# An expert layer whose products are taken from PSUM and summed in three passes, and a state scan whose rows come by DMA

### What does this kernel compute?

```python
# experts: per token a weight (comb) for each of 64 experts of 64 hidden units, and a shared one of 128
shared = jax.nn.silu(x @ sg_w.T) * (x @ su_w.T) @ sd_w.T
...
h = jax.nn.silu(jnp.einsum('th,eih->eti', x, eg_w)) * jnp.einsum('th,eih->eti', x, eu_w)
routed = jnp.einsum('eti,ehi,te->th', h, ed_w, comb)
return (shared + routed).reshape(B, S, H)

# scan: 256 channels (d), 16 states (s), one row of B and one of C per state, the same for all channels
B_ssm = ssm_in[..., 1:1 + d_state]
C_ssm = ssm_in[..., 1 + d_state:]
deltaB_u = delta[..., None] * B_ssm[:, :, None, :] * x_conv[..., None]
def step(h, inp):
    dA, dBu, c = inp
    h = dA * h + dBu
    y = jnp.einsum('bds,bs->bd', h, c)
    return (h, y)
```

### What does the change do?

In the expert stage, VectorE multiplies the activated gate by the up product straight from PSUM (`gated`, formerly GpSimd after a copy by ScalarE). After the token weight is multiplied in, ScalarE makes the rounded high half and GpSimd the low half, and the down product is `mm3` on halves, two steps later than before (LD 8, formerly 6). TensorE's order within a step becomes gate, weights, down, up. The low weights of gate and up, and both halves of the down weights, come in double-buffered chunks of seven steps; the down weights' halves are made and stored in the setup block. In the scan, the rows B and C are stored once a turn to DRAM and each is read back by a DMA broadcast to 128 partitions; formerly TensorE spread each row by a matmul and ScalarE copied it out of PSUM.

```diff
-        LC, LD = 5, 6
+        LC, LS, LD = 5, 6, 8
 # setup
+        for c in range(4):
+            r = NQK + 4 + c
+            jobs.append((raw_wd[c], "wd", pass_on(r)[:, 0:QUARTER], pass_on(r)[:, QUARTER:HALF], r))
...
+                    elif name == "wd":
+                        sp.wait_ge(s0["split_l"], n + 1)
+                        w = slice((r - NQK - 4) * QUARTER, (r - NQK - 3) * QUARTER)
+                        for dst, src in ((wd_high, high), (wd_low, low)):
+                            sp.dma_start(dst[:, w], src.bitcast(F32)).then_inc(stored[r], 16)
...
-                for r in range(NQK + 2):
+                for r in range(NQK + 8):
                     wait_stored(sp, r)
 # sync engine
+                    def load_row(s, c):
+                        if s == 0 and not c:
+                            sp.wait_ge(sem["rows_kept"], 1)
+                            sp.dma_start(bc_rows, rows_out).then_inc(sem["rows_stored"], 16)
+                            sp.wait_ge(sem["rows_stored"], 16)
+                            sp.wait_ge(sem["conv_done"], NI)
+                        if s >= 2:
+                            sp.wait_ge(sem["hc_done" if c else "dBu_done"], NI * (s - 1))
+                        row = (DS if c else 0) + s
+                        sp.dma_start((Cs if c else Bs)[:, s % 2, :], bc_rows[row:row + 1, :].broadcast_to([P, S]))\
+                            .then_inc(sem[("C_in" if c else "B_in") + str(s % 2)], 16)
...
+                        for c in range(2, -(-NJ // WCH)):
+                            load_gu(c)
+                            load_wd(c)
 # TensorE
-                    def spread(m):
-                        if m == 0:
-                            pe.wait_ge(sem["xs_done"], NI)
-                        else:
-                            pe.wait_ge(sem["spread_kept"], m)
-                        spread_row(m // 2 + (DS if m % 2 else 0)).then_inc(sem["spread_made"], 1)
...
-                        mm(bk[6][:, :], wd[:, j, :], hid[:, j % NHID, :], start=(j == 0), stop=(j == NJ - 1)).then_inc(sem["down_made"], 1)
+                        pe.wait_ge(sem["hid_h_done"], j + 1)
+                        pe.wait_ge(sem["hid_l_done"], j + 1)
+                        lo = slice(j % WCH * P, (j % WCH + 1) * P)
+                        mm3(bk[6][:, :], wd_hl[:, c % 2, 0, lo], wd_hl[:, c % 2, 1, lo], hid_h[:, j % NSPL, :], hid_l[:, j % NSPL, :],
+                            start=(j == 0), stop=(j == NJ - 1)).then_inc(sem["down_made"], 1)
...
                         if j:
-                            pe.wait_ge(sem["u_kept"], j)
+                            pe.wait_ge(sem["gated"], j)
...
                     def experts(t):
                         if t < NJ:
-                            gate_up(t)
+                            gate(t)
                         if 1 <= t - LC < NJ:
                             weights(t - LC)
                         if 0 <= t - LD < NJ:
                             down(t - LD)
+                        if t < NJ:
+                            up(t)
 # ScalarE
-                            ac(dst[:, s % 2, :], bk[5][:, :], ACT.Copy).then_inc(sem["spread_kept"], 1)
...
+                    def keep_high(j):
+                        act.wait_ge(sem["hid_done"], j) if j else act.wait_ge(sem["gated"], 1)
+                        if j >= NSPL:
+                            act.wait_ge(sem["down_made"], j - NSPL + 1)
+                        ac(hid_h[:, j % NSPL, :], hid[:, j % NHID, :], ACT.Copy).then_inc(sem["hid_h_done"], 1)
...
-                            ac(su, bk[2][:, :], ACT.Copy).then_inc(sem["u_kept"], 1)
 # VectorE
+                            V.tensor_copy(rows_out, bk[7][0:2 * DS, :]).then_inc(sem["rows_kept"], 1)
...
+                    def gated(j):
+                        dve.wait_ge(sem["silu_done"], j + 1)
+                        dve.wait_ge(sem["u_made"], j + 1)
+                        if j >= NHID:
+                            dve.wait_ge(sem["hid_l_done"], j - NHID + 1)
+                        V.tensor_tensor(hid[:, j % NHID, :], sg[:, j % 2, :], bk[2][:, :], ALU.mult).then_inc(sem["gated"], 1)
 # GpSimd
-                        Q.tensor_tensor(hid[:, j % NHID, :], sg[:, j % 2, :], su, ALU.mult).then_inc(sem["act1_done"], 1)
+                        Q.tensor_tensor(hid_l[:, j % NSPL, :], hid[:, j % NHID, :], hid_h[:, j % NSPL, :].bitcast(F32), ALU.subtract)\
+                            .then_inc(sem["hid_l_done"], 1)
```

More of the change, by code:

```diff
@@ L31 @@
 NHID = 8
-WUCH = 8
+NSPL = 3
 NJ = 1 + E // 2
@@ L103, in __init__ @@
                 lane.ve, lane.rstd = sb("ve_" + n, [P, NT]), sb("rstd_" + n, [P, NT])
+        with nc.sbuf_tensor("v", [P, NT * H * DK], F32) as v_words:
+            v = v_words[:, :].rearrange("p (a b) -> p a b", b=H * DK)
+        moe_r = sb("moe_r", [P, NT * H * DK], F32R)
         bk = [ctx.enter_context(nc.psum_tensor(f"bank{i}", [P, S], F32)) for i in range(8)]
         laneA, laneB = Lane("a", bk[4]), Lane("b", bk[5])
-        WORK, WORKR, WORKB, WORKBR = 12320 + 2 * S, 2048 + 4224 + S, 10246, S
+        WORK, WORKR, WORKB, WORKBR = 8224 + 2 * S, 6784, 10246, S
         spaces = {("A", F32): sb("work", [P, WORK]), ("A", F32R): sb("workr", [P, WORKR], F32R),
@@ L142, in layers_kernel @@
         o_raw, o_n = piece(S), piece(S)
[L144 to L147, removed]
+        WCH = 7
+        again("A", 0, 0)
+        gu_l = [[piece(WCH * P, dt=F32R) for _ in range(2)] for _ in range(2)]
+        hid_h, hid_l = piece(NSPL, S, dt=F32R), piece(NSPL, S, dt=F32R)
+        wd_hl = moe_r[:, 0:4 * WCH * P].rearrange("p (a b c) -> p a b c", b=2, c=WCH * P)
+        combT = moe_r[:, 4 * WCH * P:4 * WCH * P + S]
         sg = piece(2, S)
-        su = piece(S)
         hid = piece(NHID, S)
@@ L167, in layers_kernel @@
         Bs = spaces[("B", F32)][:, 0:NI * S].rearrange("p (a b) -> p a b", b=S)
+        rows_out = dBu[0:2 * DS, 0, :]
         dA, hc, hs = xs, ca, cb
@@ L179, in layers_kernel @@
         again("B")
-        raw_wg, raw_wu = piece(NJ * P), piece(NJ * P)
-        once = piece(NONCE)
+        HALF, QUARTER = NJ * P // 2, NJ * P // 4
+        raw_wg = piece(NJ * P)
+        once = v_words[:, 0:NONCE]
+        raw_wu = [v_words[:, NONCE:NONCE + HALF], piece(HALF)]
         raw_wv, raw_qk = piece(H * DK, lane="B"), piece(NP * 4 * P, lane="B")
         raw_win, raw_w1 = piece(2 * DI, lane="B"), piece(NJ2 * P, lane="B")
-        HALF = NJ * P // 2
+        raw_wd = [piece(QUARTER, lane="AB"[c < 3]) for c in range(4)]
         passing = [piece(HALF, dt=F32R) for _ in range(3)]
@@ L193, in layers_kernel @@
         wqk_split = nc.dram_tensor("wqk_split", (NP, P, 2, 4 * P), F32, kind="Internal").ap()
-        wg_low, wu_low = (nc.dram_tensor(n, (P, NJ * P), F32, kind="Internal").ap() for n in ("wg_low", "wu_low"))
+        wg_low, wu_low, wd_high, wd_low = (nc.dram_tensor(n, (P, NJ * P), F32, kind="Internal").ap()
+                                           for n in ("wg_low", "wu_low", "wd_high", "wd_low"))
+        bc_rows = nc.dram_tensor("bc_rows", (2 * DS, S), F32, kind="Internal").ap()
         flat = "p a b -> p (a b)"
@@ L208, in layers_kernel @@
         jobs += [(raw_win, "win", win_h[:, :], win_l[:, :], None), (raw_w1, "w1", w1_h[:, :], w1_l[:, :], None)]
-        for n, (name, raw, high) in enumerate((("wg", raw_wg, wg_h), ("wu", raw_wu, wu_h))):
+        for n, (name, raw, high) in enumerate((("wg", [raw_wg[:, 0:HALF], raw_wg[:, HALF:]], wg_h), ("wu", raw_wu, wu_h))):
             for c in range(2):
                 w, r = slice(c * HALF, c * HALF + HALF), NQK + 2 * n + c
-                jobs.append((raw[:, w], name, high[:, w], pass_on(r), r))
+                jobs.append((raw[c], name, high[:, w], pass_on(r), r))
+        for c in range(4):
+            r = NQK + 4 + c
+            jobs.append((raw_wd[c], "wd", pass_on(r)[:, 0:QUARTER], pass_on(r)[:, QUARTER:HALF], r))
         s0 = {n: ctx.enter_context(nc.semaphore(n)) for n in
-              ("small_in_", "once_in", "wv_in_", "qk_in_", "wo_in_", "win_in_", "w1_in_", "wg_in_", "wu_in_", "w2_in_",
+              ("small_in_", "once_in", "wv_in_", "qk_in_", "wo_in_", "win_in_", "w1_in_", "wg_in_", "wu_in_", "wd_in_", "w2_in_",
                "split_h", "split_l", "negA_done", "bv_made")}
-        stored = [ctx.enter_context(nc.semaphore(f"stored{r}")) for r in range(NQK + 4)]
+        stored = [ctx.enter_context(nc.semaphore(f"stored{r}")) for r in range(NQK + 8)]
         def wait_stored(eng, r):
-            eng.wait_ge(stored[r], 64 if r < NQK else 16)
+            eng.wait_ge(stored[r], 64 if r < NQK else 32 if r >= NQK + 4 else 16)
         with nc.Block() as block:
@@ L227, in _ @@
                                        (raw_win, win_in, "win_in_"), (raw_w1, w1_in, "w1_in_"), (raw_wg, wg_in, "wg_in_"),
-                                       (raw_wu, wu_in, "wu_in_"), (w2[:, :, :].rearrange(flat), w2_in, "w2_in_")):
```

(111 more changed lines are left out.)

43 lines of the change are left out of this document (11 added, 32 removed).

### What does the profiler show before the change?

One profiled execution on the slowest core, in us unless ns is written; L12 is line 12 of the kernel. 1 busy time (PEld: TensorE's weight loads), 2 busy tenths in 40 slices (PEclk: granted clock), 3 DMA queues, 4 the chain that ended last, 5 costly groups with the idle time before them and its releaser, 6 DMA issues. The chain is left out here.

```text
span 3035.5 us, 30755 instructions
## 1 busy us (share of the span) xinstructions
PE 2570.2 (85%) x9760; PEld 1410.9 (46%) x9760; DVE 1864.3 (61%) x3513; ACT 1342.4 (44%) x2832; POOL 934.0 (31%) x717
## 2 busy tenths in 40 slices
PE   3997989898988989888888988889898898889554
PEld 2554544454445544455444544455444554445212
DVE  3333468735795358844687357963597546874484
ACT  2343355443554345543554435543454335544331
POOL 0113334232342314333242323423142332424241
PEclk9898989898898989989898988989898898989755
DMA  6002000200002010020002000020100200010000
GB/s 267 28 15 82 22 21 15 75 15 32 21 15 75 12 36 22 9 81 26 21 15 66 24 32 21 15 75 12 36 22 8 82 26 21 15 54 32 4 0 4
DMA packets 34837, 110.25 MB, mean 36 GB/s; under 512 B 3168, under 2 KB 12384, under 8 KB 33760
## 3 DMA queue, kind: packets, MB, share of 16 engines
q1 hardware_dynamic: 34656, 108.08, 10.6%
HBM read 97.45 MB, written 10.62 MB: 36 GB/s over the span
## 5 line engine op out<-in xcount | busy, mean ns | idle before, releaser
L1314 POOL TENSOR_TENSOR work_b<-work_b 128x512 f32<-128x512 f32 x256 | 338.7, 1324 | 655.1 <-ACT work_b L807 364.8
L1346 POOL TENSOR_TENSOR work<-work 128x512 f32<-128x512 f32 x264 | 337.9, 1280 | 515.1 <-ACT work L919 486.9
L848 ACT ACTIVATE work<-bank,work 128x128 f32<-128x128 f32 (+3 forms) x512 | 266.5, 524 | 509.4 <-DVE work L1130 507.2
L571 PE MATMUL bank<-work 64*128 64x128 f32 (+3 forms) x1024 | 441.6, 513 | 27.4 <-ACT work L848 25.5
L1230 DVE TENSOR_TENSOR work<-work,bank 128x512 f32<-128x512 f32 x256 | 175.9, 687 | 452.9 <-PE bank L702 452.9
L1130 DVE TENSOR_REDUCE work<-bank 128x1 f32<-128x128 f32 (+3 forms) x512 | 234.0, 484 | 271.6 <-PE bank L572 268.9
L1029 DVE TENSOR_TENSOR_SCAN work_b<-work_b 128x512 f32<-128x512 f32 x256 | 331.2, 1294 | 40.9 <-ACT work_b L815 39.4
L403 PE MATMUL bank<-xT_h_a,workr 128*128 128x512 f32 x784 | 323.9, 413 | 0.0
L1322 POOL TENSOR_TENSOR work<-work 128x512 f32<-128x512 f32 x128 | 195.5, 1528 | 386.8 <-DVE work L1124 386.2
L915 ACT ACTIVATE work<-bank 128x512 f32<-128x512 f32 x264 | 157.5, 597 | 336.6 <-PE bank L403 336.4
L674 PE MATMUL bank<-work 128*128 128x512 f32 x528 | 296.3, 646 | 0.0
(11 more groups left out here) (206 smaller groups left out, 4287.2 us busy)
## 6 DMA issues: line engine op xcount, KB each, us to landing
workr<-wqk_split SPq DMA_DIRECT2D x64, 512.0 KB, 3.3
workr<-wg_low SPq DMA_DIRECT2D x24, 704.0 KB, 4.2
work<-in_wd SPq DMA_DIRECT2D x24, 704.0 KB, 4.2
workr<-wu_low SPq DMA_DIRECT2D x32, 512.0 KB, 3.6
wqk_split<-workr SPq DMA_DIRECT2D x16, 256.0 KB, 11.0
work<-in_wg SPq DMA_DIRECT2D x1, 2112.0 KB, 16.5
work<-in_wu SPq DMA_DIRECT2D x1, 2112.0 KB, 21.5
wg_low<-workr SPq DMA_DIRECT2D x2, 1056.0 KB, 4.1
```

The lines of the kernel that those rows point to most:

```text
L571: mm(o, q_rot[r, p % 2, rows], k_rot[r, p % 2, 0:N], start=True, stop=False)
L848: ac(prob[:, n % 2, PROB_OFF[qb]:PROB_OFF[qb] + N], o[:, c0:c0 + N], ACT.Exp, bias=nmax[:, un % 8:un % 8 + 1], accum_out=rsum[:, un % 8:un ...
L1314: Q.tensor_tensor(dBu[:, m % 2, :], du[:, i, :], Bs[:, s % 2, :], ALU.mult).then_inc(sem["dBu_done"], 1)
L1346: Q.tensor_tensor(hid[:, j % NHID, :], sg[:, j % 2, :], su, ALU.mult).then_inc(sem["act1_done"], 1)
```

### How long did it take before?

| what | value |
|---|---|
| median of three runs | 3061.39 us |
| the profiled execution's own time, and its span | 3037.25 us, 3035.5 us |
| PE busy | 2570.2 us (85%) |
| DVE busy | 1864.3 us (61%) |
| ACT busy | 1342.4 us (44%) |
| POOL busy | 934.0 us (31%) |
| ACT copy of the up product (L919), one | 597 ns |
| POOL product of gate and up (L1346), one of 264 | 1280 ns |

### What happened to the run time?

New time over old: 1.0336, so slower.

The changed kernel takes 3164.44 us, the median of four runs (3153.93 to 3173.87), against 3059.96 us of before on the same chip: 1.0336 times as long, with a 95% interval of 1.0288 to 1.0384. The medians differ by 104.5 us, the spans of the two profiled executions, 3154.2 and 3035.5 us, by 118.7 us. The profiled execution of before (3037.25 us) was shorter than all four timed runs (3056.41 to 3068.72 us); a trace is one execution, and the runs of before on another chip lie up to 36 us apart (3035.42 to 3071.36 us), so small differences between two traces can be chance.

A forecast was written before the change was run, and what follows sets the result against it. The prediction took TensorE to bound the expert stage, and TensorE with VectorE the attention stage. In us, 3061 - 74 (down product) - 65 (scan) + 17 (setup) + 16 (tails) = 2955, range 2895 to 3015.

The forecast's parts named there:

- the room for VectorE's product: Expert step: VectorE's added product, about 0.7 us, was claimed to fit in a step of some 2.6 us.
- the gain from the spreads: Attention stage's scan: 256 of 264 spreads leave TensorE, modelled at 178 us plus 41 us waits; 65 us counted as gained.
- the down product's term: Expert steps: three fp32r passes replace a 0.97 us fp32 product, saving about 0.28 us each, 74 us over 264.
- Tail, forecast +16 us: Expert stage's end: last down product waits for ScalarE's copy and GpSimd's subtraction, about 2 us, 16 us in eight turns.
- the two extra links: Expert stage's end: a ScalarE copy and GpSimd's 1.28 us subtraction before the last down product, together about 2 us.
- Setup, forecast +17 us: Before the first turn: loading 2.1 MB of down weights and storing 4.3 MB of halves at 389 GB/s, about 17 us.
- The way to the other side that was named: Attention gains nothing, VectorE makes expert steps 0.1 us longer; about 3120 us with setup and tails; slower given 0.07.

### Why was the prediction wrong?

The forecast was 2955 us, 106 us under before; measured are 3164.44 us, 104 us over it. The main cause of the loss is VectorE's program order at both ends of the expert stage, with TensorE at half clock behind the stalls: the two ends together cost 98.3 us in the profiled executions. With the first five gate products moved into the routing and the next sequence's normalisation moved eight steps earlier, and nothing else, the changed kernel took 3064.10 us, 1.0063 times before on its chip, and its profiled span fell by 99.6 us, from 3154.2 to 3054.6 us.

Against the forecast, stage by stage, the profiled executions miss by 225 us: 82 us at the two ends (fill +45.0 us without a term, tail +53.3 us for +16 us), 96 us in the attention stages (+30.8 us for -65 us), 40 us in the down product (-33.5 us for -74 us) and 6 us in the rest. Two steps failed by their mechanism, the room for VectorE's product and the gain from the spreads; the size of the down product's term was wrong too.

**"VectorE's added product, about 0.7 us a step, has room in a step of some 2.6 us": the step that failed first.** It is true of the steady step (VectorE busy 48 of 81 us there) and says nothing of order. Formerly ScalarE copied the up product out of its bank and GpSimd multiplied it, both while VectorE computed the routing; now the first product stands behind the whole routing in VectorE's program. TensorE has one bank for up products, so it waited 6.65 to 7.32 us a turn, and was at 0.50 of its clock when it went on. The fill, from the first activation of a gate to the first weighted product, grew by 45.0 us in eight turns; with the first products inside the routing it fell to 112.0 us, 10 us under before.

**Tail, forecast +16 us, measured +53.3 us.** The forecast priced the two extra links (ScalarE's copy, GpSimd's subtraction). They cost at most 7 us over eight turns, as the run with the earlier normalisation shows (95.7 against 88.4 us). The other 46 us came from a neighbour that the forecast did not look at: the next sequence's normalisation, at steps 31 and 32, where the last gate products now also pass through VectorE. It took 2.93 us beside GpSimd's subtraction (1.81 us at the same steps in the kernel before), and TensorE paused for 2.76 us. The rest of the tail then ran at half clock, 2.30 us a step, where with the normalisation moved away it ran at 1.34 us. The Trainium skill, page "SBUF — State Buffer", section "SBUF: two separate sides", says that VectorE and GpSimd take turns on a shared port pair by an exclusive lock, for certain VectorE operations; the trace agrees in so far as the same four operations took 1.12 us with GpSimd idle, but no run shows that the lock is the reason.

**Down product, forecast -74 us, measured -33.5 us.** The forecast let three fp32r passes of 0.69 us replace a product that held TensorE for 0.97 us, in 264 steps. The mechanism was right, the size was not. The three passes hold TensorE for 0.79 us, since the first, which stands behind the narrow weights product, takes 0.33 us instead of 0.23 us; the gain in a steady step is 0.17 us. And only the steps between the first weighted product and the last activation are at TensorE's pace; those of fill and tail gain nothing.

**Scan, forecast -65 us, measured +30.8 us over the attention stages.** The forecast counted most of the time of the 256 spreads as gained. They did leave TensorE, and the DMAs were in time (3.2 us to landing; no DMA among the waits of the attention stages). What failed is the assumption that work taken off TensorE is time gained. At equal time at half clock it is worth about 5 us a turn: stages without spreads and with 37.5 us at half clock took 186.9 and 187.0 us, stages with spreads and as much half clock 191.8 and 192.1 us. But VectorE is busy for 150 of some 190 us either way, TensorE has more holes, and its clock was halved for 403 us in these stages instead of 215 us, which eats the gain and more. With only the scan's part of the change the kernel took 3090.61 us, 1.0142 times before on its chip. With the spread matmuls put back as work that nobody reads, attention fell from 1499.5 to 1485.1 us. The Trainium skill, page "TensorE: Matmul & The Clock Gate", section "What's actually happening", says that the throttled state is the default and that activity releases it; the added idle matmuls agree, 403 us at half clock against 307 us. The clock is not shown to be all of it: VectorE's scan operation also grew, from 1294 to 1352 ns, about 15 us over 256 of them.

**Setup, forecast +17 us for loading the down weights and storing their halves: right.** The first row maximum of the first turn came at 86.9 instead of 69.3 us. The starts of the later turns cost another 8 us, with more half clock in them (82 us in the seven, formerly 61 us).

**The way to the other side that was named** had VectorE make each step 0.1 us longer and attention gain nothing, 3120 us. VectorE was the right engine and attention indeed gained nothing, but the steps became shorter: VectorE hurt by order at the two ends, not by load in the middle.

**Open:** with only the experts changed, six of seven attention stages took about 191.5 us and one 186.3 us, though their program is that of before, which has the same two patterns in the proportion of one to six. That is one execution of each; what decides the pattern was not isolated, nor what lengthens VectorE's scan operation.

### What carries over to other kernels?

When an operation moves to another engine, look at what stands ahead of it in that engine's program at the first and the last iteration, not only at the engine's busy share in the steady loop; five products placed inside the routing and one constant changed took 99.6 us off the profiled span here. Before taking work off TensorE in a stage that another engine nearly paces, ask what it will do in the holes: the work may have been what held its clock up. And price a tail by its neighbours too, since a 3 us normalisation of the next sequence cost over 6 us a turn.

### What did the hardware show that was not expected?

- Adding matmuls whose results nobody reads, 256 in all, went with shorter attention stages in the profile (1499.5 to 1485.1 us) and less time at half clock (403 to 307 us); the gain in the whole time, 1.0336 to 1.0278 times before, is not clear of noise.
- VectorE's scan operation took 1350 to 1352 ns in four kernels that get rows B and C by DMA and 1294 ns in two that spread them by TensorE.
- A pause of 2.76 us of TensorE at the start of the tail was followed by a stretch granted 0.50, in which TensorE was busy all the time (9.00 of 9 us) and a step took 2.30 instead of 1.34 us: a pause costs more than its length.
- One and the same program of the attention stage ran in 186 or in 191 us within one execution, with 24 or 34 us at half clock.
